# Softmax division moved from the probabilities to the output of P.V, in a fused three-layer decoder kernel

**Profiler page.** The page is one execution under the profiler, slowest core; times in us unless marked ns, Lnnn a source line. Parts: engine busy times, 40 slices in busy tenths (PEclk is TensorE's granted clock), DMA queues, the critical chain, the costliest instruction groups (busy, mean ns, idle before and its releaser), DMA issues.

```text
span 497.9 us, 9237 instructions; the slowest of 8 cores (492.2 to 497.9 us)
## 1 busy us (share of the span) xinstructions
PE 447.9 (90%) x3224; PEld 420.4 (84%) x3224; DVE 372.3 (75%) x899; ACT 296.9 (60%) x752; POOL 154.4 (31%) x163
## 2 busy tenths in 40 slices
PE   7697899999998799999889987998959899999991
PEld 7687899899897799999789886898949798989991
DVE  1865977776888888998998999988997726461216
ACT  4645765565675468787678657877768544323320
POOL 2241343301313414305150526203443552341002
PEclk9978999999999999999999999998969989999997
DMA  7988773867545063425530855034552232000101
GB/s 221 269 241 158 206 171 93 208 230 188 155 139 151 9 158 107 139 66 159 145 110 2 188 130 160 2 85 128 118 200 84 87 97 75 0 1 1 42 1 43
DMA packets 25198, 59.35 MB, mean 119 GB/s; under 512 B 3776, under 2 KB 4544, under 8 KB 25152
## 3 DMA queue, kind: packets, MB, share of 16 engines
q1 hardware_dynamic: 25152, 58.76, 43.8%
HBM read 32.53 MB, written 1.05 MB: 67 GB/s over the span
## 4 chain that ended last, share of the span: by engine, by line
PE 48%; DVE 31%; ACT 8%; DMA 7%; issue 5%; SPq 1%; DVEq 0%; ACTq 0%
PE job L338 27%; DVE probs L1155 9%; PE out L338 6%; DVE scores L1142 4%; PE probsT L338 4%; ACT probs L929 4%; PE scores L338 4%; DMA pack<-nat 4%; PE probsT L694 3%; DVE pT_lo L1160 3%; DMA stage<-in_acts 2%; DVE x L1081 2%; DVE x L1217 1%; DVE neg_max L1136 1%; DVE raw_max L1134 1%
## 5 line engine op out<-in xcount | busy, mean ns | idle before, releaser
L989 POOL TENSOR_TENSOR ring<-stage,ring 128x1024 fp32r<-128x1024 f32 x34 | 82.6, 2428 | 184.8 <-ACT ring L875 184.8
L338 PE MATMUL job<-region,ring 128*128 128x256 f32 x960 | 130.2, 289 | 7.2 <-DVE ring L989 2.0
L338 PEld LDWEIGHTS job<-region,ring 128*128 128x128 f32 x960 | 122.8, 196 | 8.5 <-issue 3.5
L338 PE MATMUL out<-pT_hi,region 128*128 128x256 f32 x384 | 91.5, 301 | 14.8 <-DVE pT_lo L1160 14.5
L338 PEld LDWEIGHTS out<-pT_hi,region 128*128 128x128 f32 x384 | 67.6, 194 | 19.9 <-DVE pT_lo L1160 17.3
L1155 DVE TENSOR_SCALAR probs<-probs,inv_sum 128x256 f32<-128x256 f32 x145 | 78.7, 571 | 2.2
L929 ACT ACTIVATE probs<-scores,neg_max 128x256 f32<-128x256 f32 x128 | 60.0, 478 | 32.7 <-DVE neg_max L1142 32.4
L1160 DVE TENSOR_TENSOR pT_lo<-probsT,pT_hi 128x512 fp32r<-128x512 f32 x96 | 65.7, 684 | 7.7 <-ACT pT_hi L943 7.6
L943 ACT ACTIVATE pT_hi<-probsT 128x512 fp32r<-128x512 f32 x96 | 57.6, 600 | 20.5 <-PE probsT L694 20.0
L694 PE MATMUL probsT<-ident,probs 128*128 128x128 f32 x384 | 59.7, 279 | 7.5 <-DVE probs L1155 7.5
L929 ACT ACTIVATE probs<-scores,neg_max,rstd 128x256 f32<-128x256 f32 x64 | 35.8, 565 | 37.0 <-DVE neg_max L1136 36.9
(11 more groups left out here) (129 smaller groups left out, 758.3 us busy)
## 6 DMA issues: line engine op xcount, KB each, us to landing
stage<-in_w SPq DMA_DIRECT2D x45, 512.0 KB, 3.8
pack<-nat SPq DMA_DIRECT2D x128, 128.0 KB, 2.4
pack<-nat SPq DMA_DIRECT2D x32, 256.0 KB, 5.4
stage<-in_acts SPq DMA_DIRECT2D x6, 512.0 KB, 7.7
rows_sb<-in_rows SPq DMA_DIRECT2D x3, 768.0 KB, 5.1
rows_sb<-in_w SPq DMA_DIRECT2D x3, 512.0 KB, 11.6
x<-in_x SPq DMA_DIRECT2D x2, 512.0 KB, 8.6
out<-x SPq DMA_DIRECT2D x4, 256.0 KB, 2.1
```

Of the source, the lines that this page charges most:

```text
L338: mm = pe.matmul(out, lhs[a], rhs[b], start=first and n == 0, stop=last and n == 2)
L989: ins = eng.tensor_tensor(lo, raw, hi, ALU.subtract)
```

**Starting point.**

| | us |
|---|---|
| time before, median of 3 runs | 502.7 (501.07 to 504.32) |
| span of the profiled execution, slowest core | 497.9 |
| spans of the eight cores | 492.2 to 497.9 |
| TensorE (PE) busy | 447.9 (90%) |
| VectorE (DVE) busy | 372.3 (75%) |
| ScalarE (ACT) busy | 296.9 (60%) |
| GpSimd (POOL) busy | 154.4 (31%) |
| chain that ended last | PE 48%, DVE 31%, ACT 8%, DMA 7%, issue 5% |

**Computes.**

```python
scores = jnp.einsum('bhqd,bhkd->bhqk', q, k)          # scaled and masked in the decoder layer
attn = jax.nn.softmax(scores, axis=-1)
out = jnp.einsum('bhqk,bhkd->bhqd', attn, v)
...
x = x + out @ wo                                      # heads joined; biases in the decoder layer
```

**Modification.** The probabilities stay undivided. The exponential writes its row sums into a table for a whole unit, VectorE takes one reciprocal for the unit (`inv`), GpSimd spreads it so that each head's value stands in all columns of that head (`rep`), TensorE transposes that into a job bank (four 128 by 128 transposes, job `nv`), ScalarE copies the bank into SBUF (`inv_T`), and VectorE multiplies the unit's output in PSUM by it before `out` splits it. The transposes of the probabilities wait for the exponential instead of the division. The token list is written out in full; every other token keeps its old place.

```diff
-        row_sum = sb("row_sum", [P, 2, TB])
-        inv_sum = sb("inv_sum", [P, 2, TB])
+        row_sum = sb("row_sum", [P, 2, TB, 8])
+        inv_sum = sb("inv_sum", [P, 2, TB, 8])
+        inv_T = sb("inv_T", [P, 2 * S])
...
+                elif kind == "nv":                    # TensorE, job
+                    i = name[1]
+                    pe.wait_ge(s_inv_rep, i + 1)
+                    mm = transposes(bank, [inv_T[:, t * S + c * P:t * S + (c + 1) * P] for c in range(CU) for t in range(TB)])
...
             def transpose_probs(g):
-                pe.wait_ge(s_norm, g + 1)
-                if g in ACT_NORM:
-                    pe.wait_ge(s_norm_act, ACT_NORM.index(g) + 1)
+                pe.wait_ge(s_exp, g + 1)
...
+                elif kind == "nv":                    # ScalarE, job
+                    i = name[1]
+                    ins = act.activation(inv_T[:, :], bank[:, :], ACT.Copy)
...
-            def normalise(g):                         # ScalarE
-                act.wait_ge(s_inv, g + 1)
-                tile = probs[:, g % 3, 1, :]
-                act.activation(tile, tile, ACT.Copy, scale=inv_sum[:, g % 2, 1:2]).then_inc(s_norm_act, 1)
...
             def unit_output(i):                       # ScalarE
                 layer = ITEMS[i][0]
-                act.wait_ge(s_pv, G0[i + 1])
+                act.wait_ge(s_job_done, JOB[("nv", i)] + 1)
...
+            def spread_inverse(i):                    # GpSimd
+                layer = ITEMS[i][0]
+                pool.wait_ge(s_inv, i + 1)
+                if i:
+                    pool.wait_ge(s_job_done, JOB[("nv", i - 1)] + 1)
+                pool.tensor_copy(inv_T[:, :].rearrange("p (t h e) -> p t h e", t=TB, e=HEAD[layer]),
+                                 inv_sum[:, i % 2, :, 0:HU[layer]].unsqueeze(3).to_broadcast([P, TB, HU[layer], HEAD[layer]])
+                                 ).then_inc(s_inv_rep, 1)
...
+                if kind == "nv":                      # VectorE, job
+                    i = name[1]
+                    dve.wait_ge(s_pv, G0[i + 1])
+                    ins = dve.tensor_tensor(out_ps[i % 2][:, :], out_ps[i % 2][:, :], inv_T[:, :], ALU.mult)
...
-            def inverse(g):                           # VectorE
-                dve.wait_ge(s_exp, g + 1)
-                dve.reciprocal(inv_sum[:, g % 2, :], row_sum[:, g % 2, :]).then_inc(s_inv, 1)
-
-            def normalise(g):
-                dve.wait_ge(s_inv, g + 1)
-                for t in range(1 if g in ACT_NORM else TB):
-                    tile = probs[:, g % 3, t, :]
-                    ins = dve.tensor_scalar(tile, tile, inv_sum[:, g % 2, t:t + 1], None, ALU.mult)
-                ins.then_inc(s_norm, 1)
+            def inverse(i):
+                heads = HU[ITEMS[i][0]]
+                dve.wait_ge(s_exp, G0[i + 1])
+                wait_from(dve, s_inv_rep, i - 1)
+                dve.reciprocal(inv_sum[:, i % 2, :, 0:heads], row_sum[:, i % 2, :, 0:heads]).then_inc(s_inv, 1)
```

More of the change, by code:

```diff
@@ L77 @@
 EARLY = 2
[L92 to L241, removed]
@@ L242 @@
-"""
-LAG = {"scores": 0, "exp": 0, "rcp": 1, "inv": 1, "norm": 1, "tr": 2, "att": 3}
-LATER = {"tr": 1, "att": 1}
+PLAN = """
+*k0 k0a *cT0 *xT0 *q0 k0b *v0 *k1 q0a rms0 q0b sumsq0 *xT1 v0a *cT1 v0b q1a
+s0 e0 sumsq1 q1b +q1 k1a
+s1 k1b e1
+s2 t0 e2 v1a
+s3 v1b t1 a0 *v1 e3 k2a
+s4 inv0 t2 e4 rms1 a1 k2b
+s5 t3 q2a a2 +wo1 e5
+s6 q2b +wo0 t4 a3 e6 k3a
+s7 t5 e7 +v2 a4 inv1 k3b rep0 nv0 out0
+s8 t6 e8 a5 +q2 v2a v2b
+s9 t7 a6 e9 wo0.0 q3a
+s10 q3b t8 e10 a7 +k2 v3a
+s11 t9 v3b wo0.1 e11 a8
+s12 e12 inv2 +q3 k4a t10 a9 k4b rep1 nv1 out1 q4a q4b
@@ new lines @@
+s13 t11 e13 a10 t12
+s14 +k3 e14 wo1.0 a11 +v3
+s15 wo1.1 t13 e15 a12 q5a q5b rep2 nv2 out2 inv3
+s16 e16 t14 v4a a13 v4b wo2.0 t15
+s17 e17 a14 k5a k5b
+s18 t16 +wo2 wo2.1 e18 k6a a15
+s19 t17 a16 e19 k6b rep3 nv3 out3 inv4
+s20 q6a t18 e20 a17 q6b t19 v5a
+s21 v5b a18 e21 +q4
+s22 t20 e22 wo3.0 +wo3 a19 wo3.1
+s23 t21 e23 a20 inv5
+s24 q7a t22 *k4 q7b e24 v6a a21
+s25 +q5 v6b rep4 nv4 out4 t23 a22 e25 k7a
+s26 k7b e26 wo4.0 t24 +v4 a23
+s27 t25 wo4.1 e27 rep5 nv5 out5 v7a v7b a24 inv6 wo5.0 +v5
@@ new lines @@
+s28 wo5.1 t26 e28 a25 sa0.0 sa0.1 t27
+s29 a26 e29 q8a
+s30 res.sa0 t28 q8b k8a zero0.0 e30 k8b a27 rep6 nv6 out6
+s31 t29 zero0.1 a28 v8a e31 mask.sa0 v8b inv7 +k5 wo6.0
+s32 zero1.0 wo6.1 e32
+s33 t30 a29 e33 q9a
+s34 t31 a30 e34 t32
+s35 q9b a31 rep7 nv7 out7 e35
+s36 k9a zero1.1 k9b t33 e36 +wo4 a32
+s37 wo7.0 t34 e37 a33
+s38 t35 wo7.1 e38 a34 +wo5 v9a
+s39 t36 e39 a35 inv8
+s40 v9b t37 sa1.0 e40 a36 sa1.1 t38
+s41 e41 a37 q10a
+s42 t39 q10b e42 a38
+s43 k10a t40 res.sa1 e43 a39
+s44 t41 e44 k10b rep8 nv8 out8 a40
@@ new lines @@
+s45 t42 e45 wo8.0 a41
+s46 t43 wo8.1 e46 a42
+s47 mask.sa1 +cT2.0 +q6 t44 v10a v10b a43 e47 inv9
+s48 t45 e48 k11a a44
+s49 t46 e49 a45 k11b
+s50 +k6 t47 q11a e50 a46
+s51 q11b t48 e51 a47 rep9 nv9 out9
+s52 t49 e52 a48
+s53 wo9.0 t50 wo9.1 e53 a49 v11a +q7 ln0.stats
+s54 t51 +v6 a50 ln0.center e54
+s55 t52 v11b a51 e55 inv10 k12a
+s56 t53 k12b a52 e56 ln0.rsqrt
+s57 t54 a53 e57
+s58 ln0.scale e58 t55 a54
+s59 t56 ca0.0 ca0.1 e59 a55
+s60 t57 e60 a56 rep10 nv10 out10
+s61 q12a t58 q12b e61 a57 v12a v12b +k7
@@ new lines @@
+s62 t59 e62 wo10.0 a58 +v7 wo10.1
+s63 t60 e63 a59 q13a mask.ca0
+s64 t61 inv11 a60 +wo6 e64
+s65 t62 q13b k13a e65 a61
+s66 res.ca0 t63 k13b e66 a62
+s67 t64 e67 v13a a63 v13b rep11 nv11 out11
+s68 t65 a64 wo11.0 e68 +cT2.1
+s69 wo11.1 ln1.stats t66 e69 +wo7 a65
+s70 t67 k14a ln1.center ln1.rsqrt a66 e70
+s71 t68 a67 e71
+s72 inv12 t69 e72 a68
+s73 t70 e73 a69 ln1.scale k14b
+s74 t71 ca1.0 a70 e74
+s75 ca1.1 t72 a71 e75 v14a
+s76 t73 v14b e76 a72 q14a t74
+s77 q14b rep12 nv12 out12 e77 a73 res.ca1
@@ new lines @@
+s78 t75 e78 a74 t76
+s79 wo12.0 e79 mask.ca1 a75 inv13 +w1.0 wo12.1
+s80 t77 a76 e80 q15a
+s81 t78 a77 +w2.0 e81
+s82 t79 q15b a78 e82
+s83 t80 e83 a79 k15a
+s84 t81 k15b rep13 nv13 out13 a80 e84 +w2.1 wo13.0
+s85 t82 wo13.1 a81 e85 ln2.stats
+s86 ln2.center t83 e86 a82 v15a v15b
+s87 t84 e87 ln2.rsqrt a83 +w1.2
+s88 inv14 ln2.scale t85 e88 a84
+s89 t86 +w1.1 e89 a85
+s90 t87 e90 a86 ffn0.0
+s91 t88 +w1.3 a87 ffn0.1 e91
+s92 rep14 nv14 out14 t89 +w2.2 e92 a88 h0a
+s93 h0b t90 a89 e93 wo14.0
+s94 t91 h1a e94 a90 +w2.3
@@ L247 @@
+s95 t92 h1b inv15 e95 t93 a91 wo14.1 a92
+y0 +w2.6 t94 a93 t95
+y1 res.ffn0 a94 a95 h2a +w2.5 +w1.5 +w1.4 h2b rep15 nv15 out15 h3a h3b *w2.7
+y2 wo15.0 wo15.1 *w1.6 ln3.stats ln3.center
+y3 *w2.4 h4a ln3.rsqrt h4b h5a h5b h6a +w1.7 ln3.scale
+y4 h6b
+y5 ffn1.0 h7a res.ffn1 h7b ffn1.1 ln4.stats
+y6 ln4.center
+y7 h8a h8b h9a h9b
+y8 h10a ln4.rsqrt h10b
+y9 h11a h11b
+y10 h12a h12b ln4.scale h13a h13b
+y11
+y12 h14a
+y13 h14b h15a h15b ln5.stats ln5.center ln5.rsqrt
+y14
+y15 ln5.scale
+"""
 LAYER_NAME = {"sa": SA, "ca": CA, "ffn": FFN}
+HEAD_STAGES = {"s": "scores", "e": "exp", "t": "tr", "a": "att"}
@@ L261, in entry @@
         return ("job", (kind, int(n)), "ab".index(half))
+    if kind in HEAD_STAGES:
+        return (HEAD_STAGES[kind], int(n))
     if kind == "wo":
         return ("job", ("wo", int(n), int(part)), None)
+    if kind == "nv":
+        return ("job", ("nv", int(n)), None)
     if kind in LAYER_NAME:
@@ L274, in entry @@
     return (kind, int(n))
[L277 to L281, removed]
-        for j, step in enumerate(steps):
-            g = G0[i] + j
-            for token in step.split():
-                if token in LAG:
-                    if token == "norm":
-                        out.append((token, g - LAG[token]))
-                    elif done[token] <= g - LAG[token] - (LATER.get(token, 0) if ITEMS[i][0] != L0 else 0):
-                        out.append((token, done[token]))
-                        done[token] += 1
-                else:
-                    out.append(entry(token))
-    return out + [entry(token) for token in EPILOGUE.split()]
-SCHEDULE = schedule()
-ACT_NORM = [e[1] for e in SCHEDULE if e[0] == "norm"]
+SCHEDULE = [entry(token) for token in PLAN.split()]
 JOBS = []
@@ L309 @@
 WARM_UP = 40
-DVE_LO = {entry(token)[1] for steps in [[PROLOGUE], *PLAN, [EPILOGUE]] for step in steps for token in step.split()
-          if token[0] == "*"}
+DVE_LO = {entry(token)[1] for token in PLAN.split() if token[0] == "*"}
 LN_DVE = 5
@@ L461, in decoder @@
         s_inv = sem("s_inv")
-        s_norm = sem("s_norm")
-        s_norm_act = sem("s_norm_act")
+        s_inv_rep = sem("s_inv_rep")
         s_probsT = sem("s_probsT")
@@ L924, in exps @@
             def exps(g):
-                layer, _, b = ITEMS[item_of(g)]
+                i = item_of(g)
+                layer, _, b = ITEMS[i]
                 act.wait_ge(s_max, g + 1)
                 wait_from(act, s_probsT, g - 2)
+                if g == G0[i]:
+                    wait_from(act, s_inv, i - 1)
                 for t in range(TB):
@@ L931, in exps @@
                                          scale=rstd[:, b, t:t + 1] if layer == L0 else -1.0,
```

(20 more changed lines are left out.)

**Outcome.** Slower: a run takes 4.4% more time than it did.

The changed kernel takes 523.7 us (523.2 to 525.2) against 502.7 us for the kernel before, a ratio of 1.044 (95% interval 1.038 to 1.050): by the ratio 22 us slower, by the medians 21. In some executions the cores of one die show a lower clock and a longer time, whatever the kernel; all times and ratios here leave those out, so that three executions of the changed kernel count and two of the kernel without division further down. The profiled execution has a span of 521.8 us against 497.9.

The account below looks back on a forecast made before the run. It took TensorE to be full in the first layer and VectorE nearly full in the 64 heads, with TensorE the limit everywhere afterwards. The sum -17 + 10 + 4, -3 to -4 us, gave 499 us, 488 to 511 in 8 of 10 cases.

Parts of the forecast that it names:

- TensorE, not VectorE, sets the time once the division is off VectorE: All stages: with 78.7 us of multiplications off VectorE and 11 us back, VectorE limits no stage and TensorE limits everywhere.
- What can be won is TensorE's idle time and no more: Attentions of 64 heads: about 21 us of TensorE idle time, of which some 16, and one or two around it, return.
- 10 us for 64 transposes: TensorE's added transposes, priced at 59.7 us for 384: another 10 us, half of it in the first layer, without slack.
- The multiplication, 11 us on an engine with room: VectorE gets 16 multiplications of 128 by 512, at 684 ns each: 11 us, after which VectorE limits no stage.
- New waits of 4 us in all: TensorE's transposes wait for GpSimd's spreading behind weight pieces at units 0, 4 and 15, some 2 us each: 4 us.
- The discount for idle time that was there anyway: Stands of some 2 us at units 0, 4 and 15 counted as 4 us, as some was idle time anyway.
- The way to the other side: Waits at most of 16 unit ends, 1.5 us each, and attention idle time only half recovered: time near 515 us.
- the win of 10: In the slower case, the attentions' TensorE idle time is only half recovered: -10 us.
- the 10 for the new division: In the slower case's sum, the 64 added transposes on TensorE: 10 us.

**Why the prediction was wrong.**

It forecast 499 us, 488 to 511, and gave slower by over 1% a chance of 0.24; the kernel took 524 us, 22 us slower than before. The main cause is the order of GpSimd's work: the spreading of the reciprocals, 0.61 us a unit, stood in GpSimd's queue behind the low parts of weight pieces, and once behind a memset, and TensorE, which meets the transposes in its own fixed order, stood still for it for 21.2 us in eight of sixteen units. With nothing changed but the place of the spreading, the ratio fell from 1.044 to 1.004, which is 20 us. What was left then ate up the whole gain: the old division was worth 26 us, and the new one, with its spreading in good time, cost 28. Point by point:

- **TensorE, not VectorE, sets the time once the division is off VectorE: right.** VectorE lost 66.5 us of busy time and its share of the chain that ended last fell from 31% to 11%, while TensorE's share rose from 48% to 61%.
- **"What can be won is TensorE's idle time and no more", 17 us: wrong.** With the division left out altogether the kernel was 26 us below the one before. TensorE's idle time fell by 12.3 us, and its busy time by 11.3 us too, for the same matmuls. A core that stands less was granted the full clock more of the time (0.980 against 0.966). The step took busy time for work, when part of it, an estimated 7 us at most, was time lost to the lower clock; the other 4 us stay open.
- **10 us for 64 transposes: right as TensorE's time, 9.6 us in a run without the waits, but too low as a price.** Put back alone, as jobs with reciprocals, spreading and copies, they cost 18 us; how the other 8 us divide is open.
- **The multiplication, 11 us on an engine with room, counted as free: wrong.** It stands between P.V and the high part, which used to start without it. With the multiplication alone put in, the kernel was 16 us slower than without it, and TensorE's idle time ahead of `wo` grew from 4.9 to 11.5 us. It was priced as load on VectorE and should have been priced as a link of the chain.
- **New waits of 4 us in all, from stands of some 2 us at units 0, 4 and 15: the mechanism was right, the size was not, and with the multiplication this is the step that failed most, 4 us given and 20 measured.** The three stood for 3.85, 2.62 and 2.95 us, and five others stood too. In units 1, 2, 5 and 14 the piece is a few tokens further ahead and was still not done; in unit 7 a memset stood ahead that waits for the unit's last P.V. The discount for idle time that was there anyway had some ground, since without the stands TensorE was idle for 12.8 us less and not for 21.2; but behind six of the eight stands the clock fell, and busy time fell by another 8.4 us with them.
- **The way to the other side, waits of 1.5 us at most unit ends and a time near 515 us, had the right mechanism**: half of the ends stood, for 2.7 us on average, 21.2 us in all where 24 were given. Its sum before any sharing, -10 + 10 + 24, lies near the measured +22 in part by luck: the win of 10 was too low by 16 us and the 10 for the new division by 18, and the two nearly cancel. To come from there to 515 it took 12 us off as shared, which the measured sum does not show.

The forecast's sum was -17 for the old division, +10 for the new one and +4 for the waits, together -3. The sum as measured, in ratios to the kernel before times 502 us: -26 for the old division, +28 for the new one with its spreading early, +20 for the spreading's place, together +22.

**What to carry to other kernels.**

When work moves from a loaded engine to an idle one, price the idle engine by its queue and not by its load: list what stands ahead of the new instruction there, what that in turn waits for, and whether the engine you protect meets the result before that is through. Price a link that is put into a chain between two steps of the engine that sets the end by what it delays at each pass, however free its own engine is: here sixteen instructions of 0.69 us on an engine that was busy for 62% cost 16 us. Where TensorE sets the end, count a stand's length and then look at the granted clock behind it.

**What the runs showed of the hardware.**

GpSimd's copy that spreads 8 or 16 values per partition over 512 columns took 0.60 to 0.62 us in fifteen of sixteen units (1.13 us in the last), half of the 1.2 us that was estimated from its subtraction of 128 by 1024 (2.42 us). TensorE's clock did not fall after every stand, and the length of the stand alone did not decide it: after 2.62 us without work (unit 4) it kept 1.00 in the next 4.5 us, after 2.40 us (unit 7) it was granted 0.62 in as long a stretch:

```profile
155.51 0.63 PE L627 MATMUL job<-ident,inv_T 128*128 128x128 f32 x4 [2.62 <-POOL inv_T L969]
...
205.24 0.83 PE L627 MATMUL job<-ident,inv_T 128*128 128x128 f32 x4 [2.40 <-POOL inv_T L969]
...
155.50:160.00 4.50, 4.49 (x38) 4.50 (x39) 2.52 (x4) 2.78 (x7) 0.00 (x0) 1.00 0.54 149
...
205.20:209.70 4.50, 4.46 (x25) 4.49 (x26) 2.17 (x6) 2.11 (x6) 1.48 (x1) 0.62 0.00 0
```
